# A transformer block on eight cores: new ranks for the list schedule

**Trace summary.** How to read it: one execution, slowest core, us unless ns; L and a number is a source line. 1 busy time by engine, 2 the same in 40 slices (tenths; PEclk the granted TensorE clock), 3 DMA queues, 4 the chain that set the end, 5 groups by cost and what they waited for, 6 DMA issues and landing times.

```text
span 823.5 us, 13921 instructions; the slowest of 8 cores (807.0 to 823.5 us)
## 1 busy us (share of the span) xinstructions
PE 621.4 (75%) x3728; PEld 248.1 (30%) x3728; DVE 516.9 (63%) x1151; ACT 461.0 (56%) x788; POOL 448.0 (54%) x427
## 2 busy tenths in 40 slices
PE   1786787887987978879879328752479789989883
PEld 0232333332332333333333113311134233333320
DVE  0377478886996977778969628970157737360606
ACT  0476568885996887677969418220211352546560
POOL 3256538765876776576767707963457733310202
PEclk9998899998999999899999757977589999999995
DMA  8989949999999998999999999899831103111102
GB/s 118 163 150 191 165 100 199 192 214 189 186 206 180 211 194 144 197 200 197 182 178 185 220 194 159 156 136 174 244 124 38 39 16 112 28 52 52 77 26 103
DMA packets 336220, 121.26 MB, mean 147 GB/s; under 512 B 318224, under 2 KB 323344, under 8 KB 336144
## 3 DMA queue, kind: packets, MB, share of 16 engines
q1 hardware_dynamic: 319072, 88.64, 61.2%
q0 software_dynamic: 8720, 12.32, 10.1%
q10 hardware_dynamic: 8352, 19.40, 8.0%
HBM read 44.58 MB, written 8.39 MB: 64 GB/s over the span
## 4 chain that ended last, share of the span: by engine, by line
PE 35%; SPq 23%; DMA 15%; issue 9%; DVE 6%; POOL 4%; ACT 4%; ACTq 2%; DVEq 0%; POOLq 0%
SPq L962 20%; DMA pt<-p 12%; PE psp L519 8%; PE psc L679 7%; PE psc L614 5%; PE psc L542 4%; PE pso L570 3%; POOL p L889 3%; PE psp L666 2%; PE pso L666 2%; DVE xt L749 2%; DVE s L700 2%; PE psc L626 2%; DMA x_bf<-xh 2%; ACT p L811 1%
## 5 line engine op out<-in xcount | busy, mean ns | idle before, releaser
L889 POOL TENSOR_SCALAR p<-p,alf 128x384 bf16<-128x384 bf16 (+15 forms) x256 | 296.7, 1175 | 174.9 <-DVE alf L709 174.1
L811 ACT ACTIVATE p<-s,macc 128x384 bf16<-128x384 f32 (+15 forms) x256 | 304.7, 1193 | 107.4 <-DVE s L700 66.3
L700 DVE TENSOR_SCALAR_CACHE_REDUCE s<-psc 128x1024 f32<-128x1024 f32 (+7 forms) x256 | 245.9, 984 | 84.7 <-PE psc L551 43.5
L519 PE MATMUL psp<-x_bf,w 128*128 128x512 bf16 x768 | 206.7, 403 | 34.2 <-DMA x_bf<-xh 14.7
L570 PE MATMUL pso<-pt,v 128*64 128x256 bf16 (+1 forms) x1152 | 92.6, 293 | 78.0 <-DMA pt<-p 71.5
L542 PE MATMUL psc<-kt,qo 64*128 64x512 bf16 (+3 forms) x640 | 98.0, 369 | 29.0 <-DVE s L700 22.2
L519 PEld LDWEIGHTS psp<-x_bf,w 128*128 128x128 bf16 x768 | 68.7, 102 | 125.9 <-issue 76.6
L700 DVE TENSOR_SCALAR_CACHE_REDUCE s<-psc,macc 128x128 f32<-128x128 f32 (+7 forms) x128 | 101.5, 810 | 6.4 <-PE psc L551 5.4
L749 DVE TENSOR_TENSOR xt<-psc,xt 128x1024 f32<-128x1024 f32 x28 | 34.2, 1220 | 102.5 <-PE psc L626 77.0
L570 PEld LDWEIGHTS pso<-pt,v 128*64 128x64 bf16 x1152 | 60.5, 117 | 117.1 <-issue 112.4
L938 POOL TENSOR_SCALAR va<-mv 128x1 f32<-128x1 f32 x32 | 13.2, 412 | 137.8 <-DVE mv L754 133.1
(11 more groups left out here) (60 smaller groups left out, 501.9 us busy)
## 6 DMA issues: line engine op xcount, KB each, us to landing
stg<-wh ACTq DMA_DIRECT2D x42, 256.0 KB, 5.0
xt<-xtok ACTq DMA_DIRECT2D x16, 512.0 KB, 11.4
out<-xt SPq DMA_DIRECT2D x16, 512.0 KB, 2.6
x_bf<-xh POOLq DMA_DIRECT2D x8, 512.0 KB, 20.1
U_bf<-U POOLq DMA_DIRECT2D x5, 512.0 KB, 15.1
pt<-p SPq DMA_TRANSPOSE x128, 5.8
wp_bf<-wpT POOLq DMA_DIRECT2D x4, 512.0 KB, 17.1
V<-V POOLq DMA_DIRECT2D x4, 512.0 KB, 11.5
```

The source lines that it names most:

```text
L519: mm = e.matmul(PSP[:, :], W[wi][:, 128 * cc:128 * cc + 128], x_bf[:, 4096 * n + 512 * cc:4096 * n + 512 * cc + 512], start=(cc == 0), sto ...
L700: e.tensor_scalar(S[d % 2][h][:, sc:sc + w], PSC[:, 512 * BANK[k]:512 * BANK[k] + w], -100.0, (BIG if c == 0 else macc[:, col:col + 1]), A ...
L811: e.activation(p4[:, 0:i + 1, h, :], s3[:, 0:i + 1, :], AF.Exp, scale=-1.0, bias=macc[:, col:col + 1], accum_out=ssum[:, col:col + 1]).the ...
L889: e.tensor_scalar(p4[:, 0:i + 1, h, :], p4[:, 0:i + 1, h, :], alf[:, col:col + 1], 1.0 / ACONST, ALU.mult, ALU.mult).then_inc(s_sl, 1)
```

**Starting point.**

| | before |
|---|---|
| device time, median of 3 runs | 827.4 us (824.05 to 832.47) |
| the profiled execution, its own time | 825.1 us |
| its span (slowest core; all cores 807.0 to 823.5) | 823.5 us |
| TensorE busy (matmul) | 621.4 us, 75% |
| VectorE busy | 516.9 us, 63% |
| ScalarE busy | 461.0 us, 56% |
| GpSimd busy | 448.0 us, 54% |
| mean granted TensorE clock of the slowest core | 0.903 |

**Task.**

```python
def attn(x, w_qkv, w_proj):            # 16 heads of 64, causal
    q, k, v = split(einsum('btc,oc->bto', x, w_qkv))
    a = einsum('bhqd,bhkd->bhqk', q, k) * HD ** -0.5
    a = clip(where(causal, a, -inf), -100, 100)
    e = exp(a - max(a))
    p = e / (sum(e) + 1e-6) + 1e-8
    p = p / sum(p)
    return einsum('bto,co->btc', p @ v, w_proj)

def ffn(x, U1, V1, b1, U2, V2, b2):    # 1024 -> 256 -> 4096 -> 256 -> 1024
    return (gelu(x @ U1 @ V1 + b1) @ U2) @ V2 + b2

x = layernorm(x + attn(x))             # x: (8, 2048, 1024), float32
x = layernorm(x + ffn(x))
```

**Patch.** The numbers of the table `RANK` are replaced. `list_steps`, `make_plan`, the durations in them, and the code of each instruction are the same, so each engine gets the same instructions in another order where the ranks decide. The order of the streams on each engine, lowest rank first:

| engine | before | after |
|---|---|---|
| TensorE | fill, u1 (0); mm (0.5); av, out (1); cmm, q (2); h (3) | cmm, h, out, q, fill, mm, u1, av |
| VectorE | alpha; ot; tail; head; scan; vsum | ot, alpha, head, vsum, scan, tail |
| ScalarE | ev, pb, qe, wl (0); xres (1); exp, gelu (2) | wl, xres, qe, gelu, ev, pb, exp |
| GpSimd | root, scale (0); load, wc (1); xc (2); y2 (3) | root, xc, scale, load, y2, wc |
| SyncE | late, turn (0); b2, vturn (1) | turn, b2, late, vturn |

```diff
-RANK = {"fill": 0, "av": 1, "cmm": 2, "out": 1, "u1": 0, "q": 2, "h": 3, "mm": 0.5,
-        "alpha": 0, "ot": 1, "tail": 2, "head": 3, "scan": 4, "vsum": 5,
-        "ev": 0, "qe": 0, "pb": 0, "exp": 2, "gelu": 2, "xres": 1,
-        "scale": 0, "wl": 0, "wc": 1, "load": 1, "root": 0, "xc": 2, "y2": 3,
-        "vturn": 1, "turn": 0, "late": 0, "b2": 1}
+RANK = {"fill": 4.06, "av": 5.46, "cmm": 1.47, "out": 3.75, "u1": 4.36, "q": 3.99, "h": 3.35,
+        "mm": 4.17, "alpha": 2.22, "ot": -1.32, "tail": 4.59, "head": 2.71, "scan": 4.03,
+        "vsum": 3.61, "ev": 3.68, "qe": 0.32, "pb": 4.95, "exp": 9.07, "gelu": 1.36,
+        "xres": -0.99, "scale": 1.6, "wl": -2.41, "wc": 4.68, "load": 2.74, "root": -3.58,
+        "xc": -0.37, "y2": 3.72, "vturn": 4.13, "turn": -0.98, "late": 1.47, "b2": -0.3}
```

**Effect.** Slower: a run takes 0.62% more time than it did.

| | before | after |
|---|---|---|
| device time, median | 826.06 us (20 runs) | 834.17 us (20 runs) |
| ratio after to before | | 1.0062, 95% interval 1.0033 to 1.0092 |
| the profiled execution, its own time | 825.1 us | 831.9 us |
| its span | 823.5 us | 829.9 us |
| mean granted TensorE clock of the slowest core | 0.903 | 0.891 |

The kernel became 0.6% slower, about 5 us. Some executions of both kernels were slow ones, most of them with one die at a lower clock; the ratio and the times of the median core leave them out, the medians of the device time do not.

What follows compares the result with a forecast made beforehand. From 580 us on TensorE was taken to bound the kernel, with holes of 26 us together up to 750 us. The sum was 827 - 4 - 2 + 2 = 823 us, with 810 to 835 us to hold it 8 times in 10.

Steps and rivals of the forecast that it cites:

- The attention part stays as it is: Up to about 500 us, most of the span: streams meeting on an engine keep their order, so no change expected.
- Scan ahead of tail: VectorE, behind the attention part: scan moves ahead of tail along with head; no size given.
- 10.6 us hole: VectorE chain: root wait plus tail while next head waits, in two holes; 10.6 us at most, about 4 us counted.
- H ahead of q: TensorE, behind attention: h before q feeds ScalarE earlier, 1 to 2 us gained.
- u1 last: TensorE chunk ends: u1 leaves its place behind pb, pb stands alone at 3 borders, about 0.6 us each; 2 us lost.
- The way to slower: Last transposes delayed by xc and out, TensorE idle longer, border cost doubled: about 838 us; slower by over 1% had chance 0.19.
- The lower clock: TensorE, in the slower case: longer idling makes its clock fall as in 580 to 620 us (0.72).

**Why the prediction was wrong.**

The forecast was 823 us, no change beyond 1%, leaning to faster; measured was 0.6% slower, beyond its interval. The main cause is one wait that the forecast did not price. Between attention and the feed-forward part stand four small transposing DMAs of y, the normalised rows of the first four tiles; the first matmuls of the feed-forward part (`u1`) need them. They went behind the last transposes of attention in SyncE's queue. With only those four moved back ahead of the last two, the kernel after took 814.55 us (0.989 of before); with only those four moved behind, the kernel before took 840.14 us (1.020 of before). That is about 14 us one way and 15 to 16 us the other. A gain nearly as large hides it, so the sum moved little.

Point by point:

- *The attention part stays as it is, since its streams keep their order up to 500 us.* They do not keep it: in the schedule's list VectorE's order differs from 41 us on, TensorE's from 161 us on. It cost nothing there: three quarters of the exponentials were done at 399.0 us before and 399.7 us after. At the end the last exponential came 17 us earlier (534.9 against 551.7 us), 14 us of it because scan (VectorE's pass over attention's scores) went ahead of tail (the last step of the layer norm, which writes y), as setting tail's rank back showed (548.8 us). None of it arrived: the last `av`, the matmuls with V that end attention, ended at 576.9 against 578.2 us. Between them lie the transposes, and they set the end: with tail ahead of scan again, the last scalings 15 us earlier did not bring the last `av` forward (586.1 against 584.3 us).
- *Scan ahead of tail was named as a move, and then no price was put on it.* This is the step that failed. Tail makes y, and scan leads to attention's last transposes, so the list of SyncE changes at both ends: the first y transpose moves from 505 to 525 us in the list, and the last of attention from 534 to 522 us. Setting the one rank of tail back, which also puts `u1` ahead of the last `av` on TensorE, brought the first `u1` from 599.7 back to 561.1 us. The trace of the kernel before already held the price of a place in that queue: one transpose of attention, for which the schedule's list books 2.38 us, took 14.82 us to be issued while y transposes stood behind it.
- *Head (the addition and the first step of the layer norm) ahead of tail returns 4 us of a 10.6 us hole.* It returned nothing that shows. The feed-forward part, counted from the first GELU, took 211.8 us in the kernel after with tail's rank set back, where head is ahead of tail, and 211.3 us in the kernel before with TensorE's new ranks, where tail is ahead of head; the two differ in other ranks too. The hole of 2.45 us of issue and 2.83 us of tail is still in the chain after. The forecast had read the 2.45 us as VectorE standing for the root. The timeline shows a wait of 0.58 us, and then the tail itself, 5.4 us long instead of 1.5 us while GpSimd adds. And a tail that is ready before its head starts first whatever its rank, as the forecast itself said: it should have counted zero.
- *H ahead of q gives 1 to 2 us, u1 last costs 2 us.* H makes the input of the GELU and q uses its output. H ahead of q pays, but far more than that, and u1 last cost nothing that shows. TensorE's new ranks on the kernel before shortened the feed-forward part from 226.6 to 211.3 us, and its idle time there from 24.9 to 12.7 us; setting h, q and u1 back in the kernel after lengthened the part from 205.3 to 214.6 us and the idle time from 10.8 to 19.8 us. About 7 us of it are waits of q for its GELU, which are gone after. I had read the gain as ScalarE fed earlier; it is TensorE that no longer waits. At the borders of the chunks nothing was lost: the second chunk became shorter (56.4 to 53.6 us).
- A further 6.5 us of the shorter part go with one output projection tile done ahead of the first GELU instead of behind it (211.8 us with one such tile, 205.3 us with two). Of the tile, 3.45 us stand in the chain ahead of the first GELU. How much of the rest is saved and how much only moved was not separated.
- *The way to slower was late last transposes, because GpSimd and TensorE put the layer norm's inputs and the output projection ahead of the scalings and the last `av`, 838 us.* No sum led to that number. The last scaling came 17 us earlier, so that was not the way. The lower clock that it named did come, 0.61 against 0.72 from 580 to 620 us, behind the wait for y.

The sum by what was measured, at the median core of the profiled runs: 23.8 us later start, 21.3 us shorter part, 2.5 us left. The time is that of the slowest core, which lay 9.5 us above the median core after and 7.4 us before in the timed runs; that adds 2 us.

Two loads filled the DMA engines at that place. While the last transposes of attention held SyncE's queue, four weight loads of 512 KB were under way, which GpSimd had issued from 539.2 us on instead of 556.0 us, right behind the earlier scalings. While the y transposes were landing, ScalarE's twelve loads of x ran. The median y transpose of the slowest core landed 3.1 us after its issue in both profiles, the slowest 7.2 us before and 21.7 us after. In the kernel before with the y transposes moved behind, ScalarE's loads went out only at 592.3 us, behind `u1`; there the four landed within 22.0 us of the first issue (561.4 to 583.4 us), against 26.9 us after (571.8 to 598.7 us). No run moved the loads of x alone, so their part of the wait is not shown. The Trainium skill, "DMA: Bandwidth & Descriptors", section "Issuing engines are not separate DMA queues", says that DMAs of all issuing engines run on the same 16 DMA engines and interleave; the trace agrees, since from 586 to 607 us ScalarE's loads took 86% of the time of these 16 engines and SyncE's transposes 13%.

**What to carry to other kernels.**

When the order of a queue changes, follow each step to what it makes ready, on every queue behind it, and price its place by how long its neighbours hold the queue in the trace, not by what the schedule's list books for them. This list had no term for full DMA engines: 17 us gained on ScalarE ahead of a DMA-bound stretch were worth nothing, and four transposes, 1.2 us each to issue in quiet stretches, cost 15 us behind it. Where TensorE alternates two kinds of matmuls through an activation, let the producer run ahead of the consumer. And look at a piece called "issue" in the timeline before you call it a wait.

**What the runs showed of the hardware.**

- Issuing one DMA transpose on SyncE took 1.2 us in quiet stretches, and 14.82 us (before) and 22.80 us (kernel before with TensorE's new ranks, slowest core) while weights were being loaded. Issuing four y transposes took 11.29 to 19.45 us beside loads of weights or of x.
- The two instructions of the tail on VectorE (128x1024, f32 in) took 0.81 us each in the profile before when GpSimd made no addition beside them (median of 176 on 8 cores), and 2.76 us when one ran for at least 90% of their time (median of 48). No run changed this alone.
- After a wait of 27.8 us TensorE ran the 16 matmuls of `u1` at 631 ns each, against 378 ns where it had not waited so long. In the profile after, the granted clock was 0.50, the 1.2 GHz level, from 560 to 607 us, when TensorE was busy 4.05 us of 47 us, and 0.55 from 607 to 612 us, when the first eight of `u1` ran; then it rose to 1.00, the 2.4 GHz level.
- The last `av` ended between 577 and 586 us in seven of the eight kernels (595 us in the kernel before with the y transposes last), while the last exponential ranged from 535 to 554 us.
